# Byte-view addresses, an earlier expert read and a moved PSUM copy in a routed feed-forward kernel

### What is the reference?

```python
logits = xt @ router_w.T                       # 8 experts
topk_w, topk_idx = jax.lax.top_k(softmax(logits), 2)
comb = einsum('tk,tke->te', topk_w / sum(topk_w), onehot(topk_idx))
for e in range(8):                             # H = 256, F = 704
    gate = silu(xt @ Wg[e].T)
    up = xt @ Wu[e].T
    out = out + gate * up @ Wd[e].T * comb[:, e:e + 1]
```

### What does the change do?

Three edits, quoted as they stand in the diff:

```diff
+U8 = mybir.dt.uint8
+HALF_BYTES = 2
...
+        W1_8, W2_8 = W1[:].bitcast(U8), W2[:].bitcast(U8)
...
             def neurons(e, part, kc, of):
-                return W1_16[:, bass.ds(e * 2 * W1_EXP + part * W1_EXP + kc * W1_ROW + of, P)]
+                at = part * W1_EXP + kc * W1_ROW + of
+                return W1_8[:, bass.ds(e * (2 * W1_EXP * HALF_BYTES) + at * HALF_BYTES, P * HALF_BYTES)].bitcast(F16)
 
             def features(e, part, fc):
-                return W2_16[:, bass.ds(e * 2 * W2_EXP + part * W2_EXP + fc * D, D)]
+                at = part * W2_EXP + fc * D
+                return W2_8[:, bass.ds(e * (2 * W2_EXP * HALF_BYTES) + at * HALF_BYTES, D * HALF_BYTES)].bitcast(F16)
...
+            def read_expert(c):
+                expert[c] = pe.value_load(tile_ei[0:1, c:c + 1], min_val=0, max_val=E - 1)
+
             def gate_up(c):
 
-                e = expert[c] = pe.value_load(tile_ei[0:1, c:c + 1], min_val=0, max_val=E - 1)
+                e = expert[c]
...
             turn_slots(0)
             pe.wait_ge(s["tile_ok"], 1)
+            read_expert(0)
...
                 if not last(c):
                     turn_slots(c + 1)
+                    read_expert(c + 1)
...
                     sc.activation(sig[:, n * PIECE:(n + 1) * PIECE], bank[2 + n][:, 0:PIECE], ACT.Silu,
                                   scale=unscale[c % 4][:, 0:1]).then_inc(s["sig_ok"], 1)
-                if not last(c):
-                    slots_out(c + 1)
...
             def tile_step(c):
                 mult_pieces(c)
+                if not last(c):
+                    ve.wait_ge(s["xt_done"], c + 2)
+                    ve.tensor_copy(slot16, slots_p).then_inc(s["slot_ok"], 1)
                 for prep in at_tile(TILE_NORM, c):
                     power_scale(*prep)
```

More of the change, by code:

```diff
@@ L738, in gate_up @@
                             mm = pe.matmul(bank[2 + n][:, col:col + P],
-                                           neurons(e, part, kc, of), half[:, kc * P:(kc + 1) * P], start=(k == 0), stop=(k == len(terms) - 1))
+                                           neurons(e, part, kc, of), half[:, kc * P:(kc + 1) * P],
+                                           start=(k == 0), stop=(k == len(terms) - 1))
                     mm.then_inc(s["gu_done"], 1)
```

### Where does the old version spend its time?

One profiled execution on the slowest core, in us unless ns is written; L12 is line 12 of the kernel. 1 busy time (PEld: TensorE's weight loads), 2 busy tenths in 40 slices (PEclk: granted clock), 3 DMA queues, 4 the chain that ended last, 5 costly groups with the idle time before them and its releaser, 6 DMA issues.

```text
span 296.4 us, 6888 instructions
## 1 busy us (share of the span) xinstructions
PE 213.2 (72%) x2352; PEld 184.3 (62%) x2352; DVE 180.9 (61%) x464; ACT 160.6 (54%) x281; POOL 114.6 (39%) x149
## 2 busy tenths in 40 slices
PE   1889989897611767767769777777777777777760
PEld 1526867796511766656757666676677777766650
DVE  2268499979899478755845675697444434344340
ACT  2225998987646356775745777773333333333120
POOL 1038756760008020724552172455433444442222
PEclk9999989799555779999998999999999999999796
DMA  7995157285314543745461452322322222231111
GB/s 273 334 416 219 56 191 229 54 278 189 107 35 141 197 145 123 252 97 154 125 189 33 121 159 55 56 53 41 71 55 55 53 56 55 55 55 18 20 15 20
DMA packets 15203, 35.97 MB, mean 121 GB/s; under 512 B 1920, under 2 KB 9472, under 8 KB 15172
## 3 DMA queue, kind: packets, MB, share of 16 engines
q1 hardware_dynamic: 8416, 24.00, 23.6%
q0 software_dynamic: 5152, 9.05, 15.5%
q10 hardware_dynamic: 1604, 2.51, 2.3%
HBM read 30.42 MB, written 6.17 MB: 123 GB/s over the span
## 4 chain that ended last, share of the span: by engine, by line
PE 45%; issue 23%; DMA 9%; ACT 9%; DVE 8%; POOL 2%; POOLq 1%; ACTq 0%; DVEq 0%
PE bank L738 23%; PE bank L765 11%; DMA out<-shared,dest_i 4%; PE bank L547 4%; ACT W L808 3%; DMA x<-token_rows,source_i 3%; PE bank L536 2%; ACT W L815 2%; DMA W<-in_wmod 2%; PE bank L710 1%; ACT W L821 1%; PE bank L493 1%; PE bank L502 1%; DVE W L1258 1%; POOL rows L1430 1%
## 5 line engine op out<-in xcount | busy, mean ns | idle before, releaser
L738 PE MATMUL bank<-x,W 128*128 128x128 f16 x1518 | 93.1, 224 | 45.0 <-issue 45.0
L738 PEld LDWEIGHTS bank<-x,W 128*128 x1518 | 89.8, 101 | 50.6 <-issue 50.6
L1466 POOL DMA_INDIRECT out<-shared,dest_i x23 | 36.5, 1586 | 107.0 <-DVE shared L1333 103.1
L949 ACT ACTIVATE x<-bank,unscale 128x256 f32<-128x256 f32 x69 | 32.5, 473 | 83.0 <-PE bank L738 81.5
L1312 DVE SCALAR_TENSOR_TENSOR shared<-bank,unscale,x 128x256 f32<-128x256 f32 (+1 forms) x92 | 37.9, 417 | 62.4 <-ACT x L949 61.1
L1019 DVE SCALAR_TENSOR_TENSOR W<-staged,w_scale_bits,W 128x1408 f16<-128x1408 f32 (+1 forms) x24 | 42.0, 1750 | 1.2 <-ACT W L815 0.7
L815 ACT ACTIVATE W<-staged,w_scale_bits 128x1408 f16<-128x1408 f32 (+1 forms) x24 | 36.0, 1498 | 4.5 <-DVE w_scale_bits L1000 3.1
L808 ACT ACTIVATE W<-staged 128x1408 bf16<-128x1408 f32 (+1 forms) x24 | 33.7, 1404 | 0.0
L765 PE MATMUL bank<-W,shared 128*128 x204 | 24.2, 272 | 0.5 <-issue 0.5
L765 PE MATMUL bank<-W,xn 128*128 x187 | 23.5, 282 | 0.5 <-issue 0.5
L1430 POOL DMA_INDIRECT rows<-token_rows,source_i x12 | 14.2, 1184 | 20.4 <-DVE source_i L1264 17.0
(11 more groups left out here) (173 smaller groups left out, 294.4 us busy)
## 6 DMA issues: line engine op xcount, KB each, us to landing
staged<-in_w SPq DMA_DIRECT2D x16, 704.0 KB, 5.7
staged<-in_w SPq DMA_DIRECT2D x8, 768.0 KB, 4.3
x<-in_x SPq DMA_DIRECT2D x4, 256.0 KB, 9.2
W<-in_wmod SPq DMA_DIRECT2D x2, 512.0 KB, 8.8
token_rows<-mod_rows ACTq DMA_DIRECT2D x1, 1024.0 KB
out<-x SPq DMA_DIRECT2D x4, 256.0 KB, 4.4
token_rows<-rows SPq DMA_DIRECT2D x4, 256.0 KB, 2.2
W<-in_w_in ACTq DMA_DIRECT2D x1, 896.0 KB, 7.3
```

What stands on the lines that cost most here:

```text
L738: mm = pe.matmul(bank[2 + n][:, col:col + P], neurons(e, part, kc, of), half[:, kc * P:(kc + 1) * P], start=(k == 0), stop=(k == len(terms ...
L949: sc.activation(sig[:, n * PIECE:(n + 1) * PIECE], bank[2 + n][:, 0:PIECE], ACT.Silu, scale=unscale[c % 4][:, 0:1]).then_inc(s["sig_ok"], 1)
L1466: po.indirect_dma_start(out, bass.IndirectOffsetOnAxis(dest_i[:, j:j + 1], 0), y_sb[r], None, bounds_check=last_row, oob_is_err=True, comp ...
```

### What were the times without the change?

| | |
|---|---|
| device time, median of 3 runs | 299.12 us (298.08 to 299.69) |
| the profiled execution's own time | 298.38 us |
| its span, first to last instruction | 296.4 us |
| outside the span | 2.0 us |
| busy, share of the span: PE | 213.2 us, 72% |
| DVE | 180.9 us, 61% |
| ACT | 160.6 us, 54% |
| POOL | 114.6 us, 39% |
| granted TensorE clock, mean | 0.917 |

### What was predicted before the run?

PE's sequencer list of register instructions was taken to bound late tiles, and PE by 0.4 us early ones. Tile 22 ending at 257.9 instead of 284.04 gains 26.1 us: 298.38 becomes 272.3, plus 0.7 for the median, 273.0 us (265 to 283).

### Did it help?

Faster: a run takes 7.7% less time than it did.

The changed kernel took 276.0 us (median of 4 runs, 274.99 to 277.08) where the kernel before took 299.12: a ratio of 0.923, with a 95% interval from 0.918 to 0.928. The forecast was 273.0 us in a range of 265 to 283. The profiled execution took 277.08 us, the slowest of the four; its span is 274.5 us, with 2.6 us outside it.

What follows compares the result with a forecast made beforehand.

Steps and rivals of the forecast that it cites:

- What bounds the late tiles: Tiles 12 to 22: PE's sequencer list, 0.135 us per fused register instruction; shortening it makes a tile 6.0 us.
- The clock of the last tile: Tile 22's gate and up, 5.47 us at a low clock after a 1.97 gap, returns to 3.85: 1.6 us less.
- Tile 0's list: Before tile 0's gate and up: 14 fewer instructions, 1.9 us, of which 1.7 remain; products end at 102.0 instead of 103.70.
- The early tiles: Tile 0's products to tile 12's: DVE and ACT become the bound; 7.6 + 8 x 8.3 + 3 x 5.6 + 5.5 = 96.3 us.
- chain: Early scale tiles: DVE and ACT weight preparation between products; 7.55 us becomes 8.15 with the copy, 8.3 as a mean.
- The gathers: Early tiles: PE waits for late gathered rows, 3.5 us at tile 7 and 2 at tile 4.
- The copy: Slots copied on DVE: 0.59 us (0.48 to 0.75), hidden in late tiles by 0.2 us, lengthening the early chain.
- The read: Expert's read, 0.65 us, moved ahead of down: opens a gap of about 0.2 us (0 to 0.3) in front of down.
- Two operations per address: Rival: base and offset not folded, 15 and 5 instructions, late tile 6.8 us, 281.6 us in all; chance 0.12.
- registers that keep their work: Rival: byte view lowered to the same three operations, late tile stays 7.8 us, 301.3 us in all; chance 0.05.
- The early tiles give nothing: Rival: gathers land later still, tile 12 stays at 204.2, only late tiles gain, 278.9 us; chance 0.13.
- The gathers in time: Rival: early gathers land in time as weight loads shift with the tiles, 5.5 us better, 266.5 with shorter copy; chance 0.09.

Runs made afterwards that it cites:

- The two kernels with one old list: The changed kernel with gate and up's addresses as before (22 fused instructions), 292.41 us; and with down's addresses as before (6 fused), 279.95 us.
- the copy alone: The kernel before with only the copy of the slots moved from ACT to DVE: 300.09 us, ratio 1.001.
- the one with read and copy: The changed kernel with the addresses of before, keeping the early expert read and the copy on DVE: 294.5 us, ratio 0.976.
- the addresses alone: The changed kernel with the expert read back at the head of gate and up and the copy back on ACT: 269.45 us, ratio 0.896.
- the last experiments: Gather of four tiles ahead issued before the scatter: on the addresses alone 262.45 us (up to tile 14 only, 262.62); on the changed kernel 264.32 us.
- the changed kernel with early gathers: The changed kernel with the gather issued in front of the scatter for the tiles up to 14: 264.32 us, ratio 0.886.

### Why was the prediction right, and where it wasn't?

**What bounds the late tiles: right.** The list of instructions was the bound, its price is 0.133 us per instruction and not the busy time, and both lists change by what was counted. The late tile of 5.93 us (6.0 forecast) contains a gap in front of down that averages 0.17 us over the 5.76 of a tile without gaps (0.2 forecast). The two kernels with one old list show the price as gaps of 1.25 and 0.53 us.

**The clock of the last tile: right.** Tile 22's gate and up took 3.85 us at a granted clock of 1.00, where it took 5.47 in the earlier trace rows:

```profile
257.04 3.85 PE L746 MATMUL bank<-x,W 128*128 128x128 f16 x66
```

That the gap of 1.97 us was what cost the clock is less sure. Of the thirteen profiles, late tiles of 5.47 us stand only in the kernel before (tile 22) and the copy alone (tiles 16 and 21), behind gaps of 1.95 to 1.97 us; but tiles 14 to 21 of the kernel before kept 3.85 behind gaps of 1.83 to 1.94, and tile 4 behind one of 2.00.

**Tile 0's list: right in kind, 2.2 us of gain where 1.7 were forecast.** What failed is the start that the sum took as fixed. The transposes of tile 0 begin at 97.45 us, 4.45 later than in the execution on which the sum was built. That is not the change's doing: up to there the code is the same in all kernels here, and over their thirteen profiles the start lies between 93.00 and 97.45, with 97.08 in the kernel with the copy alone and 93.13 in the one with read and copy. The forecast, carried to the profiled execution, is 272.3 + 4.45 for the start - 0.25 for the experts' tiles + 0.58 outside the span, and that is the 277.08 us measured. The error in the profiled execution is thus a term that I hadn't put into the sum, the spread of a stage that the change doesn't touch. The other three runs have no profile, so that the 3 us of the median come from there too is likely and not shown. What makes that stage vary isn't settled.

**The early tiles: the sum right, its terms wrong.** From tile 0's products to tile 12's, 96.3 us were forecast and 95.7 measured, by errors that cancel: that the sum fits is luck. The scale tiles other than 3 and 6 (1, 4, 7, 9, 10, 11, of which tile 9 contains a wait of 1.01 us for rows) took 7.1 us on average and not 8.3. Tiles 2, 5 and 8, where I had seen no chain and forecast 5.6, took 7.70, 7.48 and 7.26. DVE carries its queue over from one tile to the next, as its timeline in tile 2 shows:

```profile
117.00 1.68 DVE L1028 SCALAR_TENSOR_TENSOR W<-staged,w_scale_bits,W 128x1408 f16<-128x1408 f32 x1
118.60 0.48 DVE L1342 SCALAR_TENSOR_TENSOR shared<-bank,slot_weight,rows 128x256 f32<-128x256 f32 x1
118.99 1.51 DVE L1321 SCALAR_TENSOR_TENSOR shared<-bank,unscale,x 128x256 f32<-128x256 f32 x4
120.53 0.42 DVE L1349 COPY x<-bank 128x512 f16<-128x512 f16 x1
```

The products of tile 2 stand behind a `low` and a `result` of tile 1, and the copy behind all four. PE, done with down at 119.4, waits 1.60 us and starts tile 3 at 121.02. The chain had to be taken over two tiles, not one: pairs 1 and 2, 4 and 5, 7 and 8 took 14.4 to 14.6 us, where the forecast has 13.9. The copy's cost is not its 0.425 us but that it ties PE to DVE's queue: with the addresses alone pair 1 and 2 took 12.4 us, with the copy added 14.5.

**The gathers: right in place, too small.** For tiles 4 and 7 I had 2 and 3.5 us; they took 2.65 and 3.57, the two gathers of tiles 10 and 14, which I had not counted, another 1.01 and 0.58. What I left out of the sum, though tile 7's down in the earlier trace rows has it, is what follows such a wait. PE's timeline at tile 7, and the busy times of the next stretch (PE, PEld, DVE, ACT, POOL, then the granted clock, DMA share and GB/s):

```profile
153.23 0.40 PE L713 MATMUL bank<-ident,x 128*128 128x128 f16 x4 [3.57 <-DMA x<-token_rows,source_i]
...
154.47 3.79 PE L774 MATMUL bank<-W,xn 128*128 x17
158.05 5.01 PE L746 MATMUL bank<-x,W 128*128 128x128 f16 x66
```

```profile
154.40:158.20 3.80, 3.80 (x20) 2.67 (x21) 1.54 (x7) 3.24 (x4) 0.00 (x0) 0.50 0.01 4
```

After the wait the granted clock is 0.50, the 1.2 GHz level, and down takes 3.79 us for 2.02, gate and up 5.01 for 3.85: 2.9 us on top of 3.57, and 1.7 more in the same way after tile 4's.

**The copy: hidden in late tiles, right; its size, wrong.** I took ACT's 0.59 us, in bounds of 0.48 to 0.75; it is 0.425, below both. The row nearest in kind, an f16 pass on SBUF, misled me, since it has two sources. Here the Trainium skill (VectorE: DVE Perf Modes, "What auto-detection actually checks") was the better guide: 16-bit operands of unit step go at two elements a cycle, and the trace agrees, with 512 elements in less time than a product takes with 256 f32 (482 ns). The 0.165 us decided little beside the pairs of tiles, which took 14.4 to 14.6 us where 13.9 were forecast.

**The read: the price right, its sign not weighed.** I had the gap of 0.2 us in front of down, but not that the read, placed behind the transposes, waits with them for late rows. The read cost time in both comparisons within a session, 2.7 us beside ACT's copy (272.2 against 269.45) and 3.4 beside DVE's (275.38 against 271.93); both edits together cost some 6 us (275.4 to 276.0).

**The rivals.** Two operations per address and registers that keep their work are ruled out by the 8 fused instructions at line 738. "The early tiles give nothing" is out as well: tile 12's products end 4.75 us earlier, counted from tile 0's (95.71 against 100.46). The gathers in time didn't come about, but the last experiments show their worth: 7 us with the addresses alone, and on the changed kernel 11.1 us (264.32 against 275.38), twice the 5.5 of that rival. In the changed kernel's profile the late rows cost 7.8 us of waits and 4.6 us at the lower clock, where the sum had 5.5.

### What carries over to other kernels?

Where PE idles on "issue", read its sequencer line by line and price a register instruction by the distance between two starts: a view of a weight in the unit in which the address is formed can take out two thirds of them. Once a stage of fixed pace becomes faster, look for who fed it in time only because it was slow: here gathers, queued behind a scatter that they don't need, made PE wait 14.1 us, and putting them in front took 7 us off the time. A copy that moves to another engine takes on that engine's whole queue, not its own duration; and each edit of a bundle is to be timed alone, as the addresses alone (269.45 us) are 2.4% below the bundle, and timed again when another edit joins it, as with the gathers in front the bundle (264.3 us) comes within 1.7 us of them (262.6).

### What did the runs show of the hardware?

The DVE copy of 128 x 512 f16 from PSUM took 423 to 426 ns in all 22 cases, ACT's of the same shape 590. The granted clock of TensorE fell towards the 1.2 GHz level after waits for rows of 2.65 and 3.57 us (0.69 and 0.50 while the following down ran); the length of a wait alone doesn't decide, as PE kept its full pace after one of 2.62 us with the addresses alone (tile 10's rows) and lost it after two of 0.99 and 0.81 us, 0.4 us of transposes between them, in the changed kernel with early gathers (tile 6's rows, then DVE; down took 3.34 us at a granted 0.59). The stretch before the experts' tiles, of the same code, spread over 4.45 us between executions, more than any of the smaller edits is worth.
